# Last tile of a chunked scan: one feed-forward round's down product and its operand split set one chunk earlier

## What was changed

In the last tile alone, `ffn_down` of the round `ffn[0]` stands ahead of the state's write of chunk j = 2 (behind `pair_xT`) in place of that of chunk j = 3. Its high part is made behind `take_qh` of chunk 1 on ScalarE, ahead of `tail_xf`, in place of early in chunk 2; its low part is made on VectorE behind the state's addition of chunk 1, in place of just ahead of that of chunk 2.

```diff
@@ tensor engine, body
-                    if j == 3 and t == NT - 1:
+                    if j == 2 and t == NT - 1:
                         ffn_down(*ffn[0], 0)
                         ffn_down(*ffn[0], 1)
+                    if j == 3 and t == NT - 1:
                         ffn_g(*ffn[1])
@@ scalar engine, body
-                    if j == 2 and 0 in ffn:
+                    if j == 2 and 0 in ffn and t < NT - 1:
                         ffn_fh(*ffn[0])
...
                     if scan:
                         take_qh(t, j, s)
                     if t == NT - 1:
+                        if j == 1:
+                            ffn_fh(*ffn[0])
@@ vector engine, body
-                    if j == 2 and 0 in ffn:
+                    if j == 2 and 0 in ffn and t < NT - 1:
                         ffn_fl(*ffn[0])
...
                             x_stats(t + 2)
+                        if t == NT - 1:
+                            ffn_fl(*ffn[0])
```

## The program it belongs to

```python
def step(S, inp):                      # chunk after chunk: each needs the state of the one before
    qi, ki, vi, ei = inp
    kh = jnp.einsum('bchd,bhde->bche', ki, S)
    ...
    S = S - jnp.einsum('bchd,bche->bhde', ki * ei[..., None], v_new)
    return (S, o)
...
gate = jax.nn.silu(_quantized_matmul(x, gate_w, gate_scale))      # 512 -> 1536
up = _quantized_matmul(x, up_w, up_scale)
fuse = gate * up
return _quantized_matmul(fuse, down_w, down_scale)                # 1536 -> 512
```

## Baseline

| | before |
|---|---|
| median of 3 runs | 848.6 us (847.11 to 849.54) |
| the profiled execution | 848.27 us, span 846.5 us |
| TensorE matmul busy | 771.3 us, 91% of the span |
| VectorE busy | 668.0 us, 79% |
| ScalarE busy | 512.5 us, 61% |
| GpSimd busy | 480.2 us, 57% |
| mean granted TensorE clock | 0.979 |

### One profiled run, no edit

How to read it: one execution, slowest core, us unless ns; L and a number is a source line. 1 busy time by engine, 2 the same in 40 slices (tenths; PEclk the granted TensorE clock), 3 DMA queues, 4 the chain that set the end, 5 groups by cost and what they waited for, 6 DMA issues and landing times.

```text
span 846.5 us, 24475 instructions
## 1 busy us (share of the span) xinstructions
PE 771.3 (91%) x9068; PEld 589.4 (70%) x9068; DVE 668.0 (79%) x2689; ACT 512.5 (61%) x1356; POOL 480.2 (57%) x853
## 2 busy tenths in 40 slices
PE   7877778687889999999999999999999999979996
PEld 4656555565777686777777686777877777767795
DVE  2788997887897888878887888788887888769644
ACT  1797878687786466656556474666565564732332
POOL 5466767565756657565565647565655657437300
PEclk9899997999999999999999999999999999999999
DMA  8012120201210010000100010000100010000000
GB/s 285 28 51 64 39 76 27 75 27 43 72 39 27 2 39 14 27 3 2 51 2 26 2 53 2 27 2 2 52 2 27 2 51 2 2 1 27 26 26 26
DMA packets 16727, 28.58 MB, mean 34 GB/s; under 512 B 3520, under 2 KB 3520, under 8 KB 16608
## 3 DMA queue, kind: packets, MB, share of 16 engines
q1 hardware_dynamic: 16608, 27.02, 9.9%
HBM read 22.82 MB, written 4.19 MB: 32 GB/s over the span
## 4 chain that ended last, share of the span: by engine, by line
PE 63%; DVE 18%; POOL 8%; ACT 4%; issue 4%; SPq 1%; DMA 1%; ACTq 0%; DVEq 0%; POOLq 0%
PE bank L683 19%; PE bank L463 10%; PE bank L718 10%; PE bank L659 5%; PE bank L630 4%; POOL rho L1332 3%; PE bank L477 3%; PE bank L603 3%; PE bank L616 2%; DVE work L1666 2%; PE bank L497 2%; PE bank L638 2%; DVE work L1670 1%; DVE SQ L1682 1%; PE bank L513 1%
## 5 line engine op out<-in xcount | busy, mean ns | idle before, releaser
L1332 POOL TENSOR_TENSOR rho<-sy,cst 128x2 f32<-128x2 f32 x128 | 89.6, 700 | 200.1 <-DVE sy L1639 200.1
L630 PEld LDWEIGHTS bank<-VX,BDkR 128*64 128x64 f32 x1024 | 43.8, 138 | 61.5 <-issue 26.5
L630 PE MATMUL bank<-VX,BDkR 128*64 128x64 f32 x1024 | 56.7, 232 | 30.7 <-DVE VX L1675 29.8
L1038 ACT ACTIVATE qhR<-bank 128x64 f32<-128x64 f32 x128 | 28.5, 223 | 92.0 <-PE bank L638 91.6
L997 ACT ACTIVATE BDkR<-kR,cst 128x128 f32<-128x128 f32 x256 | 81.6, 400 | 0.0
L983 ACT ACTIVATE BDk<-bank 32x256 f32<-32x256 f32 x124 | 46.6, 376 | 57.3 <-DVE kR L1581 48.6
L1682 DVE TENSOR_TENSOR SQ<-SQ,bank 128x128 f32<-128x128 f32 x128 | 36.6, 286 | 53.9 <-PE bank L630 52.2
L1661 DVE SCALAR_TENSOR_TENSOR work<-work,rho,rR 128x32 f32<-128x32 f32 x256 | 53.2, 249 | 28.2 <-POOL rho L1332 26.8
L603 PEld LDWEIGHTS bank<-SQ,BDk 128*64 128x64 f32 x1024 | 45.9, 139 | 41.5 <-issue 39.1
L603 PE MATMUL bank<-SQ,BDk 128*64 128x48 f32 x1024 | 55.1, 227 | 16.4 <-DVE SQ L1682 15.1
L683 PE MATMUL bank<-xh,GW 128*128 128x256 f32 x384 | 65.1, 292 | 3.4 <-DVE xl L1732 3.0
(11 more groups left out here) (194 smaller groups left out, 2179.1 us busy)
## 6 DMA issues: line engine op xcount, KB each, us to landing
xt<-in_x SPq DMA_DIRECT2D x16, 256.0 KB, 2.7
x<-in_x SPq DMA_DIRECT2D x16, 256.0 KB, 2.8
out<-x SPq DMA_DIRECT2D x16, 256.0 KB, 2.0
yb<-in_gate_w SPq DMA_DIRECT2D x12, 256.0 KB, 2.6
yb<-in_up_w SPq DMA_DIRECT2D x12, 256.0 KB, 2.6
yb<-in_down_w SPq DMA_DIRECT2D x12, 256.0 KB, 2.6
Wk<-in_wk SPq DMA_DIRECT2D x1, 1024.0 KB, 7.9
Wv<-in_wv SPq DMA_DIRECT2D x1, 1024.0 KB, 9.8
```

What stands on the lines that cost most here:

```text
L630: ins = mm(dS[p, e], bdkr[:, gh, j % 4, p], VX[:, e], start=True, stop=True, skip_group_check=True)
L1332: tt(dst, src, cst[:, C_NH:C_NH + n], ALU.pow).then_inc(*one)
```

## Forecast, written ahead of the run

State-update chain and TensorE's queue alternate as the limit, the queue in chunk 3; VX stays near 751.0 us, its write comes 2.5 us earlier and later work follows, giving 846.1 us, range 844.6 to 848.2.

## On the chip

Run time stayed within half a per cent, down by 0.3%.

The changed kernel takes 845.37 us (median of 20 runs, 842.91 to 848.97) against 848.62 us before (20 runs, 845.79 to 852.09). The medians are 3.25 us apart; the ratio of the two sets of runs is put at 0.997, with a 95% interval of 0.9957 to 0.9983, which is a gain of 2.5 us, between 1.4 and 3.6.

What follows compares the result with a forecast made beforehand.

Steps and rivals of the forecast that it cites:

- the prediction's sum: Last tile, chunk 3: VX stays near 751.0 us and the state's write follows at once, 2.5 us earlier than 753.63.
- That the hole of chunk 2 has room for the down product: TensorE, chunk 2: product of about 2.1 us fits nearly whole into 2.18 us idle; write some 0.35 us later.
- That the rows of chunk 3 stay where they were: Chunk 3: VX stays near 751.0 us, as freeing VectorE ahead of chunk 2's addition about pays for the 0.35 us.
- That GpSimd absorbs the delayed rows of chunk 2: Chunk 2: the low part delays VectorE's rows by about half a microsecond; rho starts late anyway on busy GpSimd.
- With the hole filled I expect the clock to stay up: TensorE, chunk 3: clock no longer drops to 0.55; at full clock that stretch's work would be 1.6 us shorter.
- The strongest way to end slower: Chunk 2: later transposes bring half clock, product takes twice 2.1 us, write 2.5 us late; about 849.5 us.
- That the chunks behind and the final rounds move along whole: Behind chunk 3: later chunks and final rounds, with TensorE busy, shift along with the write's 2.5 us gain.

Runs made afterwards that it cites:

- the split alone: Changed kernel with the down product put back into chunk 3, only its operands' making (high and low part) still moved; 846.97 us over 10 runs, ratio 0.9983.

## Looking back

### Why the prediction came close, and which step missed

The forecast was 846.1 us in a range of 844.6 to 848.2, and 845.37 us were measured, with a ratio of 0.997 (0.9957 to 0.9983), so its direction and size held. The main cause of the gain is that the down product moved out of the stretch of TensorE's queue on which a state update waited, and into one in which TensorE had stood idle. In the kernel before, the write of the state in chunk 3 of the last tile started 2.59 us after its rows were ready; in the changed one it starts 0.06 us after. That wait had two causes, and the prediction's sum took them as one. One is the queue's length: with 8 useless matmuls put into TensorE's idle 2.18 us of chunk 2 (the hole), the product left in its old place and the clock at 1.00, the write still started 1.01 us late. The other is the clock: it was 0.55 there, behind a chunk 2 in which TensorE was mostly idle, and this cost 1.6 us: with the hole filled, that much came back.

- That the hole of chunk 2 has room for the down product: it held. The hole was 2.18 us, the product took 2.1 us, and where the clock stayed up the write of chunk 2 came 0.11 us later behind that of chunk 1, for a forecast of 0.35.
- That the rows of chunk 3 stay where they were, since the later write and the freed addition cancel: mis-sized. The addition no longer stands behind the low part, so it came 0.37 us earlier and the rows of chunk 3 0.36 us. With only the making of the product's two operands moved, and the product left in chunk 3, the stretch from the write of chunk 1 to that of chunk 3 was 0.43 us shorter.
- That GpSimd absorbs the delayed rows of chunk 2: it held. VectorE's first operation on these rows was 0.49 us later behind the write of chunk 1, as forecast (about half a microsecond), but rho, the next step, on a GpSimd that was still busy, started at the same distance, 3.15 us.
- "With the hole filled I expect the clock to stay up": this is the step that failed. It stayed up in two of three profiled executions of the changed kernel. In the other it fell at the transposes ahead of the hole, the down product ran in it, and from the write of chunk 1 to that of chunk 3 it took 11.70 us in place of 10.13. The kernel before had a fall in both of its traces (13.02 and 12.96 us). A filled hole did keep the fall away that comes behind an open one (none in five traces that reached the hole at full clock, against four of four with an open one), but not a fall that comes before it: with the operands' making moved, and nothing else added, the clock fell at the transposes in two of four traces. So the change is worth 1.3 us at equal clock, and up to 2.9 us where it also spares the fall; the three traces of the changed kernel lie 2.9, 1.3 and 2.9 us below the two of before, 2.3 on average, and the timed runs say 2.5 (1.4 to 3.6). That the sum's 2.5 us met them so closely is partly luck: it left out 0.36 us for the earlier rows of chunk 3 and took the clock's 1.6 us as certain, and the two misses pull in opposite ways.
- The strongest way to end slower, by the prediction, was a half clock in chunk 2 already, with the transposes later. That fall happened, in one trace of three, and cost 1.57 us, where the forecast had 3.4 us between its likeliest 846.1 and the 849.5 of this case: the clock was back at 1.00 before the gate product of chunk 3, and the kernel it is compared with has a fall of its own.
- That the chunks behind and the final rounds move along whole: it held to a tenth of a microsecond. From the write of chunk 3 to the end it is 92.8 to 92.9 us in each of the five traces of the two kernels.

Moving both parts was needed. The product alone, with its operands made at their old place, waited 2.82 us for the low part and made the stretch 1.43 us longer (848.4 us, ratio 1.001, 0.9996 to 1.0024). Leaving 6 of its 8 matmuls out, hole kept, brought a stretch of 11.57 us, with a fall of the clock. Moving all 8 gave 10.13 and 10.12 us without a fall and 11.70 us with one. So moving beat leaving out only where it also spared the fall; at a fallen clock the two were nearly even. The timed runs alone do not rank the variants, as their intervals overlap; the ranking rests on the traces, one to three of each kernel.

### What to carry to other kernels

Work that delays a chain in one step may be free in the step before, if TensorE waits there; it may bring as much as leaving the work out, since it also fills a hole behind which the clock may fall. Move the makers of its operands with it, or the queue stops in the middle. Before a gain is booked to a clock that stays up, look at more than one execution: the same kernel had a fall in one of three here.

### What the runs showed of the hardware that was not expected

The same instructions, up to the same distance behind the same write, met a clock of 1.00 in two traces of the changed kernel (its 8 transposes took 1.09 us) and a fallen one in a third (1.55 us), as in the kernel with the split alone (1.77 us). What TensorE had done before was thin in all of them: it stood idle for 0.45, 1.00 and 0.42 us (within 0.01 us in each) around small matmuls. The Trainium skill, in "TensorE: Matmul & The Clock Gate", section "What's actually happening", says that the gate looks at activity in windows that are free-running, not tied to the start of a kernel. The traces fit that: one program met the fall in one execution and not in two others, and over the kernels it began about 2.75 us behind the write of chunk 1 in two traces and about 7 to 8 us behind it in four (after the hole or the wait in its place). No run here shifted the kernel against such a window, so this cause is not shown.

In the kernel before, pairs of matmuls of 512 columns started 0.47 us apart at full clock (739.53 - 739.06, with 739.53 in the earlier trace rows) and 0.86 us apart at the fallen one (750.39 - 749.53). The same page of the Trainium skill gives, in its section "Wait — 56ns, not 53.3ns?", about 427 ns for one at 1.2 GHz and 216 ns at 2.4 GHz. An estimate from these figures is 854 and 432 ns for a pair. The trace agrees at the fallen clock, with 860 ns, and has 460 to 470 ns at the full one, some 30 to 40 ns more for a pair.

The eleven profiled executions reached the write of chunk 1, up to which all these kernels run the same instructions in the same order, at 737.51 to 742.27 us. That scatter of 4.8 us is larger than the whole gain, so a single pair of times can't show this change, while distances from a shared event repeat to 0.06 us where the clock did the same.
